# Four shared PSUM banks, three side chains and 156 laps in a pipelined attention kernel

**Trace summary.** The page is one execution under the profiler, slowest core; times in us unless marked ns, Lnnn a source line. Parts: engine busy times, 40 slices in busy tenths (PEclk is TensorE's granted clock), DMA queues, the critical chain, the costliest instruction groups (busy, mean ns, idle before and its releaser), DMA issues.

```text
span 1801.7 us, 21274 instructions
## 1 busy us (share of the span) xinstructions
PE 1564.1 (87%) x6666; PEld 711.5 (39%) x6666; DVE 1089.2 (60%) x1920; ACT 825.4 (46%) x1530; POOL 274.7 (15%) x305
## 2 busy tenths in 40 slices
PE   8679779899989999899889899889989889986992
PEld 5346325433443335333443335333443334332330
DVE  4534465776558574777568674877568564766601
ACT  1123202465427563466427552466327552763770
POOL 5004102100230103100130103110230113010000
PEclk9879957998979899798989899899979898986995
DMA  2000012002110303012120303012110203023001
GB/s 52 12 12 7 11 31 47 12 20 52 29 38 7 83 1 67 6 22 62 25 44 7 83 1 67 7 30 54 31 39 3 71 17 57 14 58 51 22 12 37
DMA packets 31573, 58.71 MB, mean 33 GB/s; under 512 B 14678, under 2 KB 16862, under 8 KB 31456
## 3 DMA queue, kind: packets, MB, share of 16 engines
q1 hardware_dynamic: 26272, 48.31, 12.4%
q0 software_dynamic: 4160, 6.83, 2.4%
q10 hardware_dynamic: 1024, 2.10, 0.7%
HBM read 14.37 MB, written 4.50 MB: 10 GB/s over the span
## 4 chain that ended last, share of the span: by engine, by line
PE 68%; DVE 13%; DMA 5%; ACT 5%; issue 4%; SPq 3%; POOL 2%; ACTq 1%; DVEq 0%; POOLq 0%
PE ps L1350 67%; DVE mx L1296 5%; DMA qp<-q3h 2%; ACT p L1026 2%; DVE x L1245 1%; SPq L691 1%; DMA invw<-inverse_sums 1%; POOL p L776 1%; SPq L667 1%; SPq L694 1%; ACTq L1011 1%; DVE x L1209 1%; DVE x L1208 1%; DVE x L1250 1%; DVE hn L1239 1%
## 5 line engine op out<-in xcount | busy, mean ns | idle before, releaser
L1296 DVE TENSOR_REDUCE mx<-ps 128x1 f32<-128x512 f32 x1024 | 649.4, 684 | 271.4 <-PE ps L1350 269.8
L1026 ACT ACTIVATE p<-ps 128x512 f32<-128x512 f32 x1024 | 550.3, 598 | 312.8 <-PE ps L1350 308.7
L1350 PE MATMUL ps<-kp,qp 63*128 63x512 f32 x1024 | 422.8, 514 | 65.7 <-DVE mx L1296 37.0
L1350 PE MATMUL ps<-qp,kp 64*128 64x512 f32 x1024 | 387.3, 475 | 24.1 <-ACT p L1026 19.4
L1350 PEld LDWEIGHTS ps<-qp,kp 64*128 64x128 f32 x1024 | 167.8, 195 | 368.3 <-ACT p L1026 289.6
L1350 PE MATMUL ps<-p,vt 128*32 128x512 f32 x2048 | 294.8, 631 | 3.7 <-ACT p L1026 2.4
L1350 PEld LDWEIGHTS ps<-kp,qp 63*128 63x128 f32 x1024 | 178.5, 206 | 178.9 <-DVE mx L1296 118.0
L986 ACT ACTIVATE p<-ps 128x512 f32<-128x512 f32 x128 | 76.3, 597 | 248.7 <-PE ps L1350 224.1
L1350 PE MATMUL ps<-p,vT 128*128 128x512 f32 x256 | 148.5, 682 | 1.0 <-ACT p L986 1.0
L851 POOL TENSOR_TENSOR acc<-acc,p 128x512 f32<-128x512 f32 x96 | 126.3, 1315 | 61.6 <-ACT p L986 58.4
L1292 DVE TENSOR_REDUCE mx<-ps 128x1 f32<-128x512 f32 x128 | 82.2, 684 | 43.8 <-PE ps L1350 43.7
(11 more groups left out here) (196 smaller groups left out, 1590.3 us busy)
## 6 DMA issues: line engine op xcount, KB each, us to landing
qp<-q3h SPq DMA_DIRECT2D x128, 64.0 KB, 3.5
xin<-in_x SPq DMA_DIRECT2D x8, 512.0 KB, 4.6
acc<-inverse_sums SPq DMA_DIRECT2D x16, 256.0 KB, 3.3
kp<-k3h POOLq DMA_DIRECT2D x64, 64.0 KB, 4.6
x3a<-x SPq DMA_DIRECT2D x8, 512.0 KB, 5.1
kp<-k3h SPq DMA_DIRECT2D x64, 64.0 KB, 2.5
x3b<-x3a SPq DMA_DIRECT2D x8, 512.0 KB, 3.0
ogc<-og SPq DMA_DIRECT2D x64, 64.0 KB, 2.3
```

The source lines that it names most:

```text
L1026: a.activation(p3[:, s % 2, i, :], ps[:, SB + (u + 1) % 3, :], ACT.Exp).then_inc(sem("p3_ready"), 1)
L1296: v.tensor_reduce(mx3[:, i, c, h:h + 1], ps[:, bank, :], AX.X, ALU.max).then_inc(sem("mx3_ready"), 1)
L1350: return nc.tensor.matmul(o, l, r, start=start, stop=stop)
```

**Timings so far.**

- median time: 1796.32 us (1795.55 to 1798.77, 3 runs)
- span of the profiled execution: 1801.7 us
- PE (matmul) busy: 1564.1 us, 87%
- DVE busy: 1089.2 us, 60%
- ACT busy: 825.4 us, 46%
- POOL busy: 274.7 us, 15%
- mean granted TensorE clock: 0.890
- chain that ended last: PE 68%, DVE 13%, DMA 5%, ACT 5%, issue 4%

**Task.**

```python
# L0, non-local block: 64 channels, keys pooled 2x2 to 256 pixels
f = einsum('bcn,bcm->bnm', conv(x, theta), maxpool2(conv(x, phi)))
x = bn(conv(einsum('bnm,bcm->bcn', softmax(f), maxpool2(conv(x, g))), W)) + x
# L1, wavelet block: Haar transform, 1x1 fusion, 7x7 spatial gate, channel gate, 1x1, inverse Haar
fused = relu(bn(conv(haar(x), fusion)))
spatial = sigmoid(conv7x7([mean_c(fused), max_c(fused)])) * fused
chan = sigmoid(mlp(mean(spatial)) + mlp(max(spatial))) * spatial
x = inverse_haar(relu(bn(conv(chan, proj)))) + x
# L2, attention over 1024 pixels, one head of 128 channels
q, k, v = (conv(group_norm(x, 16), w) for w in (wq, wk, wv))
x = x + conv(einsum('bcj,bij->bci', v, softmax(q^T k / sqrt(128))), wp)
# L3, attention, 8 heads of 16 channels, then an MLP of 32
q, k, v = split(conv(group_norm(x, 32), w_qkv))        # 8 heads each
x = x + conv(einsum('bhdj,bhij->bhdi', v, softmax(q^T k * temp)), w_out)
x = x + conv(gelu(conv(group_norm(x, 32), w_mlp1)), w_mlp2)
```

**Change tried.** One pool of four banks (0, 1, 2 and 7) serves the maxima's tiles, the turned maxima and every step of the side chains. Which bank an entry gets is worked out when the kernel is built, and each entry on TensorE waits only until its bank's previous holder was read. The waits that kept the chains apart on bank 7 go. Head norm and tail become a chain of their own and L0 of `bt + 3` another, so three chains run side by side in place of two. The tables are new: 156 laps in a window for 180, other laps for almost every step, and maxima tiles in other numbers a lap. In laps 0 to 17 of a window the maxima's tiles come after the chains' steps, in the later ones before them. The matmuls of ones of the last window are no longer there (the table has no `beside`).

```diff
 STEADY = {
-    "laps": 180,
+    "laps": 156,
+    "late": (0, 18),
...
-    "tiles": ("000000002222211500102111111111011100111111111111102111121111110011111000000...",
-              "000000000000000000000000000000000000000000000000000000000000001100000123000002120210000...",
-              "0000...(lap 92)1031111112101111111111111101111111111112101111111111110110211111100000000...",
+    "tiles": ("000413000440002020312000000010222011003110210111022003103000102000130000000...",
+              "0000000000000000000000000000000000000000000000000000000000100000010003000000000000120140003...",
+              "0000...(lap 92)40022000102120102103140012102122010212120111231003020202030000000"),
...
         "PE": {
-            "L1": {0: 0, 2: 2, 4: 4, 8: 8, 10: 8, 13: 10, 15: 11},
-            "Q2": {1: 14, 3: 14, 5: 19, 7: 22, 9: 26, 11: 30, 13: 33, 15: 37},
-            "Q3": {0: 37, 1: 41, 3: 45, 5: 50, 7: 57, 9: 61, 11: 65, 13: 69, 15: 73},
-            "TL": {0: 78, 2: 82, 5: 88, 7: 89, 9: 91, 11: 94, 13: 95},
-            "L0": {0: 105, 2: 108, 4: 111, 6: 114, 8: 118, 10: 119, 12: 122, 14: 126, 16: 130, 19: 135, 21: 138, 23: 142, 25: 146, 27: 152, 29: 155, 31: 155, 33: 156, 35: 161},
+            "L1": {0: 0, 2: 1, 4: 2, 8: 8, 10: 12, 13: 22, 15: 22},
+            "Q2": {1: 29, 3: 35, 5: 51, 7: 51, 9: 51, 11: 51, 13: 51, 15: 51},
+            "Q3": {1: 55, 3: 59, 5: 77, 7: 83, 9: 83, 11: 83, 13: 83, 15: 83},
+            "TL": {0: 12, 2: 12, 5: 16, 7: 21, 9: 23, 11: 75, 13: 75},
+            "L0": {0: 25, 2: 25, 4: 27, 6: 55, 8: 61, 10: 61, 12: 69, 14: 69, 16: 72, 19: 82, 21: 88, 23: 88, 25: 88, 27: 99, 29: 101, 31: 101, 33: 101, 35: 101},
...
 LAST = {
...
-    "beside": 71,
...
+BANKS = (0, 1, 2, 7)
...
+def chains_of(bt, plan):
+    if plan is FIRST_PLAN:
+        return ([("LS", bt + 1), ("L1", bt + 1), ("Q2", bt + 1), ("L1", bt + 2), ("Q2", bt + 2), ("Q3", bt + 1)],
+                [("L0", bt + 1), ("L0", bt + 2), ("L0", bt + 3)])
+    return ([("L1", bt + 2), ("Q2", bt + 2), ("Q3", bt + 1)], [("HN", bt + -1), ("TL", bt + -1)], [("L0", bt + 3)])
...
 class Ring:
...
+        self.last, self.banks, self.previous = {}, {}, {}
+        free, read, drained = {bank: 0.0 for bank in BANKS}, {bank: -1 for bank in BANKS}, 0.0
+        for p, entry in order:
+            bank = min(self.pool(p), key=lambda k: (read[k] >= p, free[k]))
+            if entry in self.side:
+                name, k = entry
+                read[bank] = max([p] + [plan.at[engine].get(name, {}).get(k + 1, 0) for engine in ("DVE", "ACT")])
+                free[bank] = max(free[bank], read[bank]) + plan.hold
+            elif entry[1] is None:
+                read[bank] = plan.turned["ACT"][entry[0]]
+                free[bank] = read[bank] + plan.hold
+            else:
+                drained = max(p, drained, free[bank]) + 1.0
+                free[bank], read[bank] = drained + 0.5, -1
+            self.banks[entry] = bank
+            self.previous[entry] = self.last.get(bank)
+            self.last[bank] = entry
...
+    def free(self, eng, sem, entry):
+        before = self.previous[entry]
+        if before is not None:
+            self.drained(eng, sem, before)
+        elif self.before is not None and self.banks[entry] in self.before.last:
+            self.before.drained(eng, sem, self.before.last[self.banks[entry]])
...
+            def place(bt, stage, k):
+                entry = stage_name(at.plan, bt, stage), k
+                at.ring.free(pe, sem, entry)
+                return at.ring.bank(entry)
...
             def non_local(bt):
-                yield at(bt, "L0", 0)
-
-                wait(pe, sem("x1_ready"), bt + -1, NH)
-                wait(pe, sem("xo_ready"), bt + -4, NH)
-                if not bt.is_early():
-                    wait(pe, sem("v3_ready"), bt + -2, NH)
-                wait(pe, sem("x_in"), bt, 16)
                 for h in range(NH):
                     yield at(bt, "L0", 2 * h)
-                    if h:
-                        wait(pe, sem("theta_ready"), bt, NH, h)
-                    mm(ps[0:CI, bank_of(bt), :], wth[:], half(xin, h)).then_inc(sem("theta_ps"), 1)
+                    if h == 0:
+                        wait(pe, sem("x_in"), bt, 16)
+                    mm(ps[0:CI, place(bt, "L0", 2 * h), :], wth[:], half(xin, h)).then_inc(sem("theta_ps"), 1)
```

More of the change, by code:

```diff
@@ L50 @@
+    "copy2": (96, 110),
+    "den2": (103, 114),
+    "inv2": (94, 115),
+    "spread2": (95, 123),
+    "out2": (110, 123),
     "base2": 32,
-    "rec2": (99, 116),
+    "rec2": (99, 115),
     "vt": (0, 153),
[L53 to L57, removed]
@@ L85 @@
             "LS.0": {0: 4},
[8 rows of a table removed]
[8 rows of a table added]
         },
         "Pool": {
[L96 to L101, removed]
+            "LS.0": {0: 6},
+            "L1.0": {0: 6},
+            "Q2.0": {4: 31},
+            "L1.1": {0: 39},
+            "Q2.1": {4: 108},
+            "Q3.0": {4: 130},
             "L0.0": {26: 13},
-            "L0.1": {26: 42},
-            "L0.2": {26: 124},
+            "L0.1": {26: 35},
+            "L0.2": {26: 127},
         },
         "SP": {
[L107 to L112, removed]
+            "LS.0": {0: 1},
+            "L1.0": {0: 1},
+            "Q2.0": {0: 8},
+            "L1.1": {0: 8},
+            "Q2.1": {0: 8},
+            "Q3.0": {0: 8},
             "L0.0": {0: 0, 18: 12},
-            "L0.1": {0: 18, 18: 35},
-            "L0.2": {0: 58, 18: 115},
+            "L0.1": {0: 18, 18: 30},
+            "L0.2": {0: 62, 18: 118},
         },
@@ L136 @@
-    "turned": {"DVE": (69, 83, 157), "PE": (71, 87, 157), "ACT": (71, 89, 158), "SP": (72, 90, 158)},
-    "moved": (82, 110),
+    "laps": 156,
+    "late": (0, 18),
+    "scores2": (0, 0, 2, 2, 2, 3, 4, 4, 4, 6, 9, 10, 11, 11, 15, 15),
+    "values2": (1, 3, 3, 3, 6, 8, 8, 8, 10, 10, 13, 13, 15, 15, 17, 18),
+    "copy2": (6, 19),
+    "den2": (9, 22),
+    "inv2": (16, 19),
+    "spread2": (16, 23),
+    "out2": (12, 40),
+    "base2": 1,
+    "rec2": (9, 22),
+    "vt": (0, 85),
+    "packed": (3, 86),
@@ L199 @@
-    "turned": {"DVE": (69, 86, 157), "PE": (71, 89, 157), "ACT": (73, 89, 157), "SP": (73, 90, 158)},
-    "moved": (82, 110),
+    "laps": 156,
+    "late": (0, 18),
+    "scores2": (0, 0, 2, 2, 2, 3, 4, 4, 4, 6, 9, 10, 11, 11, 15, 15),
+    "values2": (1, 3, 3, 3, 6, 8, 8, 8, 10, 10, 13, 13, 15, 15, 17, 18),
+    "copy2": (6, 19),
+    "den2": (9, 22),
+    "inv2": (16, 19),
+    "spread2": (16, 23),
+    "out2": (12, 40),
+    "base2": 1,
+    "rec2": (9, 22),
+    "vt": (0, 85),
+    "packed": (3, 86),
@@ L245 @@
+            "HN": {0: 7, 2: 7, 3: 7},
+            "TL": {15: 80},
+            "L0": {0: 8, 18: 70},
+        },
+    },
 }
@@ new lines, in read_out @@
+def read_out(eng, sem, bt, stage, k):
+    if stage == "LS":
+        wait(eng, sem("b2_ready"), bt)
+    elif stage == "L0":
+        if k < 4:
+            wait(eng, sem("theta_ready"), bt, NH, k // 2 + 1)
+        elif k < 8:
+            wait(eng, sem("pooled"), bt, NH, k // 2 - 1)
+        elif k < 16:
+            wait(eng, sem("nm0_ready"), bt, 4, k // 2 - 3)
+        elif k == 16:
+            wait(eng, sem("wg_ready"), bt)
+        elif k < 27:
+            wait(eng, sem("p0_ready"), bt, 2 * NH, (k - 17) // 2)
+        elif k == 27:
+            wait(eng, sem("diag0_ready"), bt, NH, 1)
+        elif k < 33:
+            wait(eng, sem("inv0_ready"), bt, NH, (k - 27) // 2)
+        else:
+            wait(eng, sem("x1_ready"), bt, NH, (k - 31) // 2)
+    elif stage == "L1":
+        name, per, n = {0: ("fused_ready", 1, 1), 2: ("sp_ready", 2, 2), 4: ("sg_exp", 1, 1), 8: ("hid_ready", 1, 1),
+                        10: ("chm_exp", 1, 1), 13: ("pj_ready", 4, 2), 15: ("pj_ready", 4, 4)}[k]
+        wait(eng, sem(name), bt, per, n)
+    elif stage in ("Q2", "Q3"):
+        t = stage[1]
+        if k < 5:
+            wait(eng, sem(("vd" if k == 1 else "var") + t + ("" if k == 1 else "_ready")), bt)
+        else:
+            name = ("q" + t + "_split", "k" + t + "_split", "v" + t + "_ready")[(k - 5) // 4]
+            wait(eng, sem(name), bt, NH, (k - 5) // 2 % 2 + 1)
+    else:
+        name, per, n = {0: ("x4_ready", NH, 1), 2: ("x4_ready", NH, 2), 5: ("vd4", 1, 1), 7: ("var4_ready", 1, 1),
+                        9: ("gelu_ready", 1, 1), 11: ("xo_ready", NH, 1), 13: ("xo_ready", NH, 2)}[k]
+        wait(eng, sem(name), bt, per, n)
@@ L283, in is_number @@
         return isinstance(self.b, int) and self.b + self.off == n
-    def is_early(self):
-        return isinstance(self.b, int) and self.b + self.off < 3
     def exists(self):
@@ L313, with __init__ @@
 class Ring:
-    def __init__(self, bt, plan):
-        self.bt, self.plan = bt, plan
+    def __init__(self, bt, plan, before=None):
+        self.bt, self.plan, self.before = bt, plan, before
```

(164 more changed lines are left out.)

272 lines of the change are left out of this document (120 added, 152 removed), and 122 rows, old and new, of tables (FIRST, LAST, PRODUCTS, STEADY).

**Estimate beforehand.** TensorE was taken to bound the kernel unevenly: full between the seams, idle or slow at them. From 1796 us, minus 72 (full periods), minus 8 (first window), plus 6 (missing ones) gave 1722 us, range 1650 to 1785.

**Effect.** Change in run time: -4.5%.

The changed kernel takes 1711.19 us (1708.88 to 1725.39, 3 runs) where the kernel before takes 1796.32 us: a ratio of 0.9553, with a 95% interval of 0.9493 to 0.9614. The profiled execution spans 1709.5 us, 92.2 us less than the 1801.7 us of before, at a mean clock of 0.908 where it was 0.890. Ratios and intervals leave out runs more than 1.5% above a kernel's fastest, and those of the experiments are against runs of the kernel before made beside them (medians 1800.15 and 1794.48 us).

A forecast was written before the change was run, and what follows sets the result against it.

The forecast's parts named there:

- Its three terms: Whole kernel: 72 us won in six full periods, 8 us won in the first window, 6 us given back at the end.
- The full periods: Steady windows: side chains with their own banks, three side by side, win 12 us in each of 6 periods, 72 us.
- the 12 of 30: Each period of about 200 us: some 30 us of TensorE idle or slow, of which 12 us go.
- a place where the prediction saw nothing to win: Between the seams: TensorE slices read 10.00 busy of 10 at clock 1.00, so no gain there.
- The first window: First window: the same chains stand behind one another there, so 8 us are won.
- The end: Last heads: the matmuls of ones go, the clock may fall in part, and 6 us are given back.
- the chain behind the last heads: After the last heads: the final 44 us stay as they are.
- The rival: Clumped maxima: TensorE waits for VectorE's 0.70 us maxima, clock falls, 3 us more lost each period, about 1815 us; slower 0.11.

**Why the prediction was right, and where its terms were wrong.**

**The time and its direction held.** 1722 us were predicted, in a range of 1650 to 1785; it is 1711.19, from 1796.32, a ratio of 0.9553 (0.9493 to 0.9614). That the sum came within 11 us is in part luck. Its three terms were mis-sized: by the traces 122.6 us were won where it had 80, and 30.4 us given back where it had 6.

**The main cause.** The new tables take the side chains' matmuls out of the stretch between two images' heads and put them beside the heads, and a freely shared pool of four banks lets TensorE do that without waiting. The stretch between the heads went from 74.6 to 57.5 us (209 matmuls to 163), while the heads took 50 more matmuls in 128.2 us for 127.0. A period went from 202.2 to 183.2 us. Each half of this was undone by itself. With the pool kept and the steady windows' old laps put back, a period took 215.0 us and the kernel 1895.44 us. With the new laps kept and the same four banks divided, two for the chains and two for the maxima, a period took 240.6 us and the kernel 2109.99 us, with 20.1 us a period of TensorE waiting for VectorE's maxima. So neither half was a gain without the other, in the forms that were tried; with three banks for the maxima and one for the chains the new laps can't run at all. That the attention's own order was new is not the cause: with its old laps the stretch between the heads stayed at 55.4 us and the period at 184.1. Which of the moved steps bring how much stays open but for one: L0's last five steps on TensorE, put back between the heads, lengthened the period by 2.9 us of the 19.0.

**The full periods: right mechanism, too small.** The prediction counted 30 us of each period as idle or slow, expected the change to win 12 of them, and took six periods: 72 us. Measured were 19.0 us in each of four and 20.0 us in a fifth, 96 us in all; the sixth, from image 5 to image 6, gained nothing (175.9 to 177.3 us).

The step that failed is the 12 of 30. I sum the four periods between image 1's first head and image 5's in both traces, and count half of the busy time at half clock as lost. This is an estimate, since it takes a matmul to be twice as long at half clock. For each period:

| us a period | before | after | difference |
|---|---|---|---|
| TensorE idle | 18.1 | 11.9 | -6.2 |
| lost to the half clock | 14.0 | 4.3 | -9.7 |
| the matmuls at full clock | 170.1 | 167.0 | -3.1 |

So about 16 of some 32 us went, not 12 of 30. The other 3 us are from a place where the prediction saw nothing to win: it said that between the seams TensorE reads 10.00 busy of 10 at a clock of 1.00. Those slices read 9.15 to 10.00. And one image's heads, 127.0 us long, held 7.6 us of idle time, and 5.5 us were lost to the half clock in the step between their two groups; after the change it is 4.4 and 0. By the same estimate the stretch between the heads gave up 13.0 us of work at full clock and the heads took up only 9.9, so some 3 us of matmuls now overlap with others. Which ones was not separated; maxima that come in clumps, on either half of the array, are the likely ones.

**The clock at the seams.** The 812 matmuls of a period are 171.70 us busy at a clock of 0.97 after (831.8 to 1017.7 us), and were 182.46 us busy at 0.93 (907.2 to 1109.1 us):

```profile
907.20:1109.10 201.90, 182.46 (x812) 82.00 (x810) 135.24 (x236) 102.92 (x191) 31.70 (x32) 0.93 0.17 35
```

```profile
831.80:1017.70 185.90, 171.70 (x812) 84.44 (x812) 128.17 (x236) 102.30 (x191) 30.14 (x33) 0.97 0.19 40
```

Of the 16.0 us between these two periods, 10.8 are busy time and 5.2 idle time. The falls to half clock of the steady windows come behind holes, as at 840 to 850 us of the changed kernel (6.36 of 10 busy, 0.83). By the section "What's actually happening" of the Trainium skill's page "TensorE: Matmul & The Clock Gate", the throttled state is the default and activity lifts it. The seams of both traces agree: before the change, slices of 0.50 to 0.58 came behind holes, and after it there are fewer of both. The last heads do not agree, for there TensorE stayed at 0.50 for 50 us while it was 92 to 97% busy (the last section); there the measurement decides.

**The first window.** 8 us were predicted, and the first head came 26.6 us earlier (341.2 to 314.6 us). This stretch also holds window 0's laps ahead of its heads, a seam that changed as the later ones did.

**The end: the term named the wrong cause.** The prediction gave back 6 us for the missing matmuls of ones. Behind image 5's first head 30.4 us were given back, and 26.6 of them are the tail's place in the last window, which the prediction didn't look at: the last window got the steady windows' table, in which the tail comes at laps 12 to 75. There is no attention there to cover its transfer, so TensorE, which takes its work in the order of the table, waited. The gap before the last image's heads grew from 29.6 to 45.2 us, and the time from their first exponential to that of their second group from 48.9 to 59.9 us. With the tail alone put back behind the first heads, the two were 26.8 and 48.2 us, and the kernel took 1684.17 us (0.9365 of before), 27 us less than the change. With the matmuls of ones alone put back it took 1708.14 us, 3 us less, which is inside the noise. So the prediction's 6 us for the ones were not confirmed either, though without them the last heads often ran at half clock. The prediction also said that the chain behind the last heads would stay, and it did: 44.9 us before, 43.0 after.

**The rival.** The prediction's rival, that clumps of maxima would make TensorE wait for VectorE, did not happen: 0.4 us of such waits in a whole period. It is a real mechanism, though. With the four banks divided, two for the maxima and two for the chains, it is 20.1 us a period.

The section "PSUM bank collisions raise a hardware error" of the Trainium skill's page "PSUM — Partial Sum Buffer" asks for semaphore guards by bank and quadrant, or more simply by bank, and not by address. Both kernels here guard by bank, so a small product keeps its whole bank until it is read. What such guards cost when banks are short is the 20.1 us a period that TensorE waits for VectorE with the divided banks. No run here shows a collision.

**What to carry to other kernels.**

When chains of small dependent steps run beside a long throughput-bound stretch, move them out of the stretches that have nothing to cover them, and give them and the bulk tiles one pool of banks with a wait on the bank's last reader: here neither the laps (240.6 us a period with the banks divided) nor the pool (215.0 with the old laps) was worth anything alone, where both together took a period from 202.2 to 183.2 us. A table tuned for the steady windows must be looked at again for the last one, where the work that covered a transfer is gone; that cost 27 us here. And add up idle time and half clock over the long stretch too before calling it full: the heads here read 9 to 10 busy of 10 in most slices, and still took up 50 more matmuls in 1.2 us more.

**What the runs showed of the hardware that was not expected.**

A TensorE that is busy nearly all the time can stay at half clock. With the tail of the last window put back behind the first group of heads, the last group of heads has score products on 64 rows and value products on 32 columns only:

```profile
1610.00:1620.00 10.00, 9.22 (x30) 2.46 (x33) 0.00 (x0) 5.98 (x12) 0.00 (x0) 0.50 0.00 0
1620.00:1630.00 10.00, 9.30 (x34) 2.47 (x27) 0.00 (x0) 4.63 (x9) 0.00 (x0) 0.50 0.01 2
```

From 1600 to 1650 us it stayed at 0.50, the 1.2 GHz level, while it was 92 to 97% busy. The four heads' steps take 4.07 us there (score group to score group, 1612.98 to 1617.05 us) where the kernel before, with the matmuls of ones beside them, took 2.67 (1748.92 to 1751.59 us in its chain of waits). The step itself is as long without the ones once the clock is 1.00: 2.67 us in the changed kernel (1642.14 to 1644.81 us). The same stretch, with the tail put back and matmuls of ones on the other half of the array, returned to 1.00:

```profile
1600.00:1610.00 10.00, 9.28 (x39) 2.24 (x38) 1.50 (x2) 7.34 (x11) 0.00 (x0) 0.79 0.13 52
1610.00:1620.00 10.00, 9.33 (x60) 3.60 (x56) 0.00 (x0) 7.00 (x14) 0.00 (x0) 0.87 0.01 2
1620.00:1630.00 10.00, 8.87 (x60) 2.87 (x62) 0.00 (x0) 7.96 (x16) 0.00 (x0) 1.00 0.00 0
```

So such a stretch can be at either level: without the ones the changed kernel came back to 1.00 by 1640 us in its one profile, and five other profiled kernels with the same heads in the last window did not. This probably spreads the times as well: they lie 23 us apart with the tail put back (1676.02 to 1699.08) and 8 us with the ones as well (1681.85 to 1689.36), 17 us apart in the change (1708.88 to 1725.39) and 3 us with the ones alone (1706.31 to 1709.35). That the ones hold the clock up rests on three profiles with them and six without; what in them does it was not tested.
